# Filler matmuls beside the transposes of the first attention, in another number and place

## The diff under test

Each block's transposes get three fillers ahead of them, behind the wait for the exponentials and for the free bank. They write the bank that the transposes then overwrite. The single filler behind the mix of blocks 0 to 3, issued in the loop's turns 2 to 5, goes away. No other engine's program changes.

```diff
@@ -428,6 +428,7 @@
                     pe.wait_ge(a_p_parts, w - 1)
                 else:
                     pe.wait_ge(a_k_parts, len(CHUNKS_A))
+                keep_clock(A_T + w % 2, 3)
                 for g in range(KV_A):
                     last = pe.transpose(PS[0:KEYS_A, A_T + w % 2, g * P:(g + 1) * P], pa[:, w % 2, g, :], ident[:, :])
                 last.then_inc(a_turned, 1)
@@ -475,8 +476,6 @@
                 turn_a(w)
                 if w >= LAG_A:
                     mix_a(w - LAG_A)
-                    if w < BLOCKS_CHUNK + LAG_A:
-                        keep_clock(A_END, 1)
             for w in range(BLOCKS_A - LAG_A, BLOCKS_A):
                 mix_a(w)
```

## What the kernel has to compute

```python
# x: (4, 512, 128). First attention: 16 heads of 8, 4 key/value heads,
# each query sees its last 23 tokens and every 23rd token before them.
x = _layernorm(x + _L0_attn_ref(x, Wq, Wk, Wv, Wo))
# Then six layers: local attention (16 heads of 64, window 32, l2-normed and rotated q and k), gated MLP.
for i in range(6):
    x = attn_layer(shift_tokens(x), Wqkv[i], q_scale[i], k_scale[i], Wo[i]) + x
    x = ffn_layer(shift_tokens(x), ln_g[i], ln_b[i], W1[i], b1[i], W2[i], b2[i]) + x
x = _layernorm(x1 + x)   # x1 is the first layer norm's output

# the first attention, per head and position:
s_loc = einsum('bhsd,bhswd->bhsw', q, k_loc) * scale        # masked
s_str = einsum('bhsd,bhnd->bhsn', q, ks) * scale            # masked
p = softmax(concatenate([s_loc, s_str], -1), -1)
out = einsum(p_loc, v_loc) + einsum(p_str, vs)
```

## The kernel as it stood

| | |
|---|---|
| time, median of 3 runs | 491.69 us (489.08 to 496.27) |
| profiled execution, its own time | 490.07 us |
| its span on the slowest core (core 6) | 488.3 us; cores 475.3 to 488.3 |
| busy in the span | PE 431.8 us, DVE 398.6, ACT 384.6, POOL 280.9 |
| core 6, 25 to 35 us | PE busy 9.74 us, DVE 6.51, ACT 6.07; granted clock 0.50 |
| core 6, 35 to 45 us | PE busy 9.15 us, DVE 6.21, ACT 8.52; granted clock 0.50 |
| granted clock on core 6, 12 to 15, 15 to 17, 17 to 19 us | 0.86, 0.81, 0.52 |
| granted clock on core 6, 48 to 52, 52 to 56 us | 0.56, 0.81 |
| chain on core 6 at 49.19 us | 3 fillers, 1.49 us |

### Profiler output for the unedited kernel

One profiled execution on the slowest core, in us unless ns is written; L12 is line 12 of the kernel. 1 busy time (PEld: TensorE's weight loads), 2 busy tenths in 40 slices (PEclk: granted clock), 3 DMA queues, 4 the chain that ended last, 5 costly groups with the idle time before them and its releaser, 6 DMA issues.

```text
span 488.3 us, 23304 instructions; the slowest of 8 cores (475.3 to 488.3 us)
## 1 busy us (share of the span) xinstructions
PE 431.8 (88%) x8768; PEld 336.5 (69%) x8782; DVE 398.6 (82%) x1424; ACT 384.6 (79%) x1562; POOL 280.9 (58%) x430
## 2 busy tenths in 40 slices
PE   9898889999999979888898998798998989898794
PEld 4566456777777767777786776686776768777663
DVE  2665689897999976899998989959999998999622
ACT  2567358796979876989889888949898998988834
POOL 0400478766577864587765758745778765576100
PEclk9655788887888886999799979959989999899879
DMA  7700023231112240121231112401212310001000
GB/s 173 222 2 1 1 56 80 63 88 61 38 57 58 68 126 12 44 77 55 60 111 47 58 55 58 129 19 38 59 55 80 116 30 25 24 26 31 21 1 16
DMA packets 22863, 28.60 MB, mean 59 GB/s; under 512 B 4192, under 2 KB 20960, under 8 KB 22752
## 3 DMA queue, kind: packets, MB, share of 16 engines
q1 hardware_dynamic: 22752, 27.10, 19.5%
HBM read 18.24 MB, written 0.20 MB: 38 GB/s over the span
## 4 chain that ended last, share of the span: by engine, by line
PE 53%; ACT 21%; DVE 12%; issue 12%; DMA 1%; SPq 1%; DVEq 0%; POOL 0%; ACTq 0%
PE PS L616 8%; PE PS L634 8%; ACT L863 6%; PE PS L534 5%; PE PS L521 5%; ACT heads L836 5%; PE PS L564 4%; ACT pe L811 3%; PE PS L658 3%; PE PS L587 2%; ACT sq L786 2%; PE PS L665 2%; DVE rt L1015 2%; PE PS L390 2%; PE PS L549 2%
## 5 line engine op out<-in xcount | busy, mean ns | idle before, releaser
L1174 POOL TENSOR_TENSOR rsum<-rt 128x256 f32<-128x256 f32 (+1 forms) x144 | 100.2, 715 | 70.2 <-DVE rt L1015 35.9
L1162 POOL TENSOR_TENSOR sq_lo<-sq 128x256 bf16<-128x256 f32 (+1 forms) x144 | 91.4, 643 | 56.1 <-ACT sq L786 54.9
L811 ACT ACTIVATE pe<-sh,rn 128x64 f32<-128x64 f32 x288 | 96.7, 337 | 1.7
L836 ACT ACTIVATE heads<-PS 64x128 f32<-64x128 f32 (+1 forms) x288 | 75.0, 260 | 15.2 <-PE PS L616 12.2
L616 PE MATMUL PS<-pT,v_before 32*128 32x64 bf16 x1584 | 67.7, 196 | 5.5 <-ACT heads L836 5.1
L521 PE MATMUL PS<-xs,w_qkv 128*128 128x128 bf16 (+1 forms) x864 | 71.0, 224 | 1.5 <-issue 1.1
L786 ACT ACTIVATE sq<-PS 128x256 f32<-128x256 f32 (+1 forms) x144 | 52.6, 366 | 23.2 <-PE PS L521 21.0
L616 PE MATMUL PS<-pT,v_own 32*128 32x64 bf16 x1584 | 66.5, 194 | 0.0
L616 PEld LDWEIGHTS PS<-pT,v_before 32*128 32x128 bf16 x1584 | 45.8, 96 | 27.8 <-issue 16.3
L1004 DVE STREAM_SHUFFLE partner<-PS 128x256 f32<-128x256 f32 (+1 forms) x144 | 60.9, 423 | 0.0
L521 PEld LDWEIGHTS PS<-xs,w_qkv 128*128 128x128 bf16 x864 | 55.8, 102 | 4.0 <-issue 2.7
(11 more groups left out here) (116 smaller groups left out, 971.7 us busy)
## 6 DMA issues: line engine op xcount, KB each, us to landing
w_qkv<-in_w_qkv SPq DMA_DIRECT2D x48, 192.0 KB, 3.2
v_before<-v_own SPq DMA_DIRECT2D x72, 96.0 KB, 2.0
wo<-in_wo SPq DMA_DIRECT2D x6, 512.0 KB, 4.4
w<-in_w SPq DMA_DIRECT2D x6, 384.0 KB, 4.5
v_before<-v_own SPq DMA_DIRECT2D x48, 32.0 KB, 1.9
w<-in_w SPq DMA_DIRECT2D x6, 192.0 KB, 5.9
rot<-in_rot SPq DMA_DIRECT2D x1, 768.0 KB, 6.1
wq_a_sb<-in_wq_a SPq DMA_DIRECT2D x1, 256.0 KB, 2.8
```

Source lines behind the costliest of these rows:

```text
L811: last = act.activation(pe_[:, n % R3, cols], sh[:, n % R3, cols], ACT.Exp, scale=rn[:, n % R4, 2 * j + h:2 * j + h + 1], accum_out=total[ ...
L836: last = act.activation(dst[:, g:], src[:, g:], ACT.Copy)
L1162: pool.tensor_tensor(pairs_of(sq_lo[:, n % R3, c, :])[:, :, u:], pairs_of(words)[:, :, u:], pairs_of(part(words, HIGH))[:, :, u:], ALU.sub ...
L1174: pool.tensor_tensor(pairs_of(rsum[:, n % R4, c, :])[:, :, u:], turned_by(0), turned_by(1), ALU.add).then_inc(rotsum[c], 1)
```

## A guess before measuring

It took TensorE at half clock, then ScalarE, to bound the first attention, with ScalarE setting the pace once the clock rose. Terms of -1.8, -1.5 and +2.6 us gave about -0.7 us, so 491.0 us, range 485 to 501.

## Measured

Change in run time: -1.5%.

| | before | changed |
|---|---|---|
| time, median | 490.97 us (20 runs, 488.45 to 496.27) | 487.04 us (20 runs, 479.55 to 491.91) |
| ratio of the times | | 0.9854, 95% interval 0.9819 to 0.9890 |
| profiled execution, its own time; span | 490.07 us; 488.3 us | 479.55 us; 477.8 us |
| spans of the cores in it | 475.3 to 488.3 us | 466.2 to 477.8 us |
| mean core over all runs | 481.5 us (42 runs, experiments' runs among them) | 477.2 us (20 runs) |

What follows compares the result with a forecast made beforehand.

Steps and rivals of the forecast that it cites:

- the clock rises and stays: First attention: three dense fillers a block lift TensorE from 0.50 within two or three blocks; chance of no rise one in eight, about 503.5 us.
- what sets the pace behind the rise: First attention at the higher clock: ScalarE's exponentials, reads and copy set the pace at 2.35 us a block.
- The 2.56 us: First attention before the change: time per block, from two blocks taking 5.13 us between transposes at 28.61 and 33.74 us.
- the 0.2 us a block of the sum: First attention after the rise: 2.35 us a block against 2.56, over some nine blocks 1.8 us saved.
- what the fillers cost first: First attention, the two blocks before the clock rises: 1.3 us lost in each, 2.6 us together.
- what the clock gives behind the blocks: Mixes, norms and first projections: about 1.5 us saved, as they no longer run at the lower clock.
- nothing was put down for the layers: Beyond the first attention: the sum has no term; gains over 2% would need effects far beyond this 30 us stage.

## Looking back

### Why the prediction was wrong

The prediction was 491.0 us, in effect no change; the kernel is faster by 1.5%, some 7 us by the ratio and 4.3 us on the mean core (2.6, if the 1.7 us by which the runs of before differed between the chip sessions come off).

**Right: the clock rises and stays.** It said that three dense fillers a block would lift TensorE from the lower level (1.2 GHz) within two or three blocks and hold it. They do, on all eight cores: granted 0.50 to about 24 us at most, then 1.00 to 50 us, where the kernel before sat at 0.50 to about 50 us on six cores and came up for 7 or 10 us on the other two. With one filler a block, the clock rose and was lost again; with three in the first two blocks only, it fell back by 30 us; with none it stayed at 0.50. The Trainium skill, "TensorE: Matmul & The Clock Gate", Part 1, says it this way: the throttled state is the default, and activity releases it. The traces agree in that the added matmuls released it on every core; time recorded as busy was not enough, for in the kernel before, TensorE was recorded busy for 9.74 of 10 us and was still granted 0.50. By the Trainium skill, "Trainium Kernel Development and Optimization", Best Practices, matmul busy time is no measure of how near to its peak an engine is; here 5.00 of 5 us busy stood for 47 matmuls at one clock and 68 at the other.

**Wrong: what sets the pace behind the rise.** It let ScalarE set the pace at 2.35 us a block, by adding four exponentials of 253 ns, four reads of 188 ns and a copy of 583 ns. Those records overlap. On the chain of waits the eight instructions take 1.09 us and the copy 0.48 or 0.49, so this work needs 1.6 us a block. TensorE, fillers included, still sets the pace up to block 8, at 2.07 us a block. The 2.56 us that this was set against was also misread: that stretch holds two of the old fillers of 0.45 us, which the change removes. In blocks 6 and 7, without old fillers, the pace went from 4.90 to 4.46 us for the two. So the 0.2 us a block of the sum is about what the clock gave there, but by another mechanism, which is luck; over blocks 2 to 11 the changed kernel made good 2.4 us, where the sum had 1.8, and some 1.0 of the 2.4 is the old fillers' going (the kernel with no fillers reaches the last block 1.0 us sooner than the kernel before).

**About right: what the fillers cost first.** It took 2.6 us for the blocks before the rise; on the slowest core the first six fillers took 1.39 + 1.28 us, and on the mean of the cores block 1's transposes came 2.4 us later. So the blocks come out even: counted from the start of the stage, the last block's transposes start at 26.9 us before and at 27.0 us changed.

**Too small: what the clock gives behind the blocks.** It put 1.5 us on the mixes, norms and first projections. From the last block's transposes to the first projection the kernel before takes 4.8 us and the changed one 3.4. Of the difference 0.85 us are the four fillers ahead of the projections, which both kernels have (1.71 and 0.86 us on one core). From there to ScalarE's first table load, late in the first layer, it is 50.5 and 49.3 us, 0.3 of it from two cores of the kernel before at 0.81. That is 2.2 to 2.5 us in place of 1.5. The sum had given everything up to here about -0.7 us. It is -2.7 us as measured, 0.2 of it ahead of the first new filler.

**Wrong: nothing was put down for the layers.** It closed its sum at the end of a 30 us stage. The six layers behind it, the same code, took 382.4 us before and 377.1 us after in the profiled executions, with 54 and 40 us at the lower level. A microsecond there goes with 0.305 us (fitted over the 64 cores of eight profiled executions), so those 14 us stand for 4.3 of the 5.3 us. Averaged over all runs the whole gain is 4.3 us, which leaves about 2 us for the layers if the part ahead of them is the same in every run; with an interval of 1.3 us on the 4.3, and 1.7 more in doubt between sessions, that rest is not clear of nothing. The mean granted clock over all runs (0.920 against 0.895) rose by no more than the first attention alone accounts for. Either the layers usually gain less than in the profiles, or part is given back at the third level, 0.81.

**The main cause.** The gain is the clock. Taking the old fillers off without new ones made the mean core 1.0 us faster, with TensorE at half clock as before; the changed kernel is 4.3 us faster. The change removes those fillers too, so 1.0 us of its gain is had by leaving work out, and the other 3.3 us (1.6, if the doubt between sessions comes off) come with the clock. The ratios alone, 0.9873 (0.9795 to 0.9952) without fillers and 0.9854 (0.9819 to 0.9890) changed, don't tell the two kernels apart; the mean core does. But inside the first attention the clock pays for little more than its own fillers: two blocks took 4.32 us at half clock with none and 4.14 us at full clock with six, and the first projection started at 47.6 and 47.2 us.

What the clock gives is gained behind the blocks. From the last block's transposes to the first projection it took 3.4 us in the changed kernel and 3.6 with fillers in blocks 8 to 11 alone, the two with full clock there, and 4.7 to 5.0 us in the kernel before and in those with no fillers, fillers in the first two or eight blocks, or one a block. At the entrance the cores at full clock needed 49.0 to 49.9 us in the same two kernels, against an average of 50.2 in the kernel before (its six cores not at 0.81) and 50.3 with fillers in the first eight blocks. How the rest of the gain hangs on the blocks isn't shown. Fillers in blocks 0 to 7 alone, with the first projections at half clock again, gave 3.0 us (+- 1.7); fillers in blocks 8 to 11 alone, with the projections at full clock, gave 0.8 (+- 1.2). Neither part alone is shown to give the whole, and the full clock at the exit isn't enough for it: the last four blocks' fillers first run at half clock, and the first projection starts at 48.7 us, as in the kernel before.

**Open.** Why the layers see fewer low stretches isn't settled, nor whether they do in most runs. Their time at 0.50 was 36 to 40 us in the four profiled executions of kernels with three fillers in at least four late blocks or in the first eight (blocks 0 to 11, the same with ten more fillers behind, 0 to 7, 8 to 11), and 49 to 56 us in the other four. That is one execution of each, and the intervals of the times don't tell the group apart. A later start of the layers didn't bring the low stretches back. The change moves the fillers and adds to them at once; three fillers at the old place, behind the mixes, were not run, so what the place is worth isn't known.

### What to carry to other kernels

Don't add up the records of an engine to get its pace: take the period from the chain of waits, where overlapping instructions are counted once. A filler pays when it holds the clock for work behind it, and its own cost at both levels belongs in the sum; with one a block, which let the clock fall again, the mean core was no faster (+0.4 +- 1.6 us), with three it was 4.3 us faster. Compare with the kernel that has no fillers at all, and place by place: up to the last block that kernel was ahead of the changed one by 1.1 us. Look, too, whether the stretch that a pace is read from holds work that the change removes. Where a kernel's later stages lose time to the lower clock in changing places, carry the sum past the edited stage, and measure many runs of all cores, for the two profiled executions here showed 8.1 us between their mean cores (481.6 and 473.5), about twice the gain of all runs.

### What the runs showed of the hardware

TensorE was granted three levels, not two: 1.00, 0.50, and 0.81, the last on two or four cores at once, and only between 12 and 173 us of the execution. In the profiled execution before, cores 6 and 7 stood at it for over 120 us. In the windows of cores 6 and 5, over one stretch:

```profile
70.00:100.00 30.00, 27.62 (x603) 0.81 0.24 61
```

```profile
70.00:100.00 30.00, 26.73 (x609) 1.00 0.22 64
```

The core at 0.81 issued nearly as many matmuls. By the fit over the 64 cores of eight profiled executions the layers take 0.023 us longer for each microsecond at 0.81, against 0.305 at 0.50: this pipeline has slack for a fifth less clock, but not for half. The Trainium skill, "TensorE: Matmul & The Clock Gate", "Seeing it yourself", puts 13/16 down to a limit on peak current that takes a whole die; the 0.81 agrees with 13/16, and in this execution two cores alone had it (6 and 7, with 4 and 5 at 1.00), so its reach was not four cores each time. In the execution with ten more fillers ahead of the layers cores 2 to 5 had it together.

The ScalarE exponential with its sum is recorded as two instructions, 253 and 188 ns, and four such pairs end 1.09 us after the first begins, not 1.76.
